# Transformer stack with a routed expert layer: second list's table ahead of the capacity search, pass results copied by ScalarE, GpSimd's steps half a pass later

### Which function is being tuned?

```python
logits = jnp.einsum('td,ed->te', h, router_weight)              # 4096 tokens, 8 experts
probs = jax.nn.softmax(logits, axis=-1)
topk_probs, selected = jax.lax.top_k(probs, 2)                  # weights, normed to sum 1
capacity = math.ceil(1.25 * 8192 / 8)                           # 1280 rows per expert, by weight
keep = slot < capacity
pre  = jnp.einsum('ech,edh->ecd', expert_inputs, ff_pre_act_weight)   # 128 -> 512
gate = jnp.einsum('ech,edh->ecd', expert_inputs, gate_weight)
expert_out = jnp.einsum('ecd,ehd->ech', pre * jax.nn.silu(gate), ff_post_act_weight)
out = jnp.zeros((T, DMODEL)).at[st].add(eo_flat[dispatch] * kept_w[:, None])
```

### What does the change do?

The first list's passes are put in another order: all 24 wide ones, then all 7 narrow ones. The copy of a pass's result out of PSUM goes from VectorE to ScalarE, same place in the list. GpSimd's parts of `ln`, `chosen`, `place` and `rows_at` become kinds of their own (`ln_`, `choose`, `pick`, `number`), which `route` and `list_rows` place half a pass behind VectorE's parts. A scatter unit stands in every second pass instead of every pass. The second list's table stands between the routing and the search; `lines` is cut in two (`lines`, `rows_of`) and works with one comparison and differences of the table's columns (`more_at`) where it had two comparisons and a subtraction.

By the code the steps now stand at: route from 2.0 (`ln`) to 5.1 (`choose`); `table` 6.1, `spans` 7.0, `lines` 7.1, `rows_of` 8.0; `weigh` 8.1; search at 9.0 to 23.1; scatters of batch 6 at 4.1, 6.1, 8.1, 10.1 and of batch 7 at 14.1, 16.1, 18.1, 20.1; `locate` 22.1; `keep` to `share` at 27.0 to 28.1. Passes 24 to 30 are the narrow ones.

```diff
-    for h, widths in ((0, [256] * 22 + [128, 128, 256] * 2 + [128] * 3), (1, [256] + [128, 256] * 7)):
+    for h, widths in ((0, [256] * PAIRS[0] + [128] * SINGLES), (1, [256] + [128, 256] * SINGLES)):
...
+    EMPTIED["place"] = ("place_", "pick")
+    EMPTIED.update({"ln": ("ln_",), "chosen": ("choose",), "rows_at": ("number",)})
...
     def list_rows(b):
-        add("place", b)
-        yield
-        yield
-        add("rows_at", b)
-        yield
+        fill("place", b)
+        fill("place_", b)
+        yield
+        fill("pick", b)
+        yield
+        fill("rows_at", b)
+        yield
+        fill("number", b)
         yield
         for t in range(4):
             add("scatter", b, t)
-            yield
-            yield
+            for _ in range(4):
+                yield
...
         yield from route(NB - 1)
         now["chosen"] = True
+        while now["half"] == 0:
+            yield
+        yield from table(1)
         yield from capacity()
...
         yield from list_rows(NB - 1)
-        yield from table(1)
+        add("locate", 1)
+        yield
...
+        def outward(p):                       # now in scalar_program
+            i, w = p % 2, PASSES[p][1]
+            ACTE.wait_ge(*s_out.at(p))
+            if p >= 2:
+                ACTE.wait_ge(*a_eo[i].at(p // 2))
+            S.copy(eo[i][:, 0:w], po[i][:, 0:w]).then_inc(*s_eo.inc(p))
...
         def lines(h):
-            V.tensor_tensor(grid[0], t, end[:, None, :].broadcast_to(wide), ALU.is_ge)
-            V.tensor_tensor(grid[1], t, base[:, None, :].broadcast_to(wide), ALU.is_ge).then_inc(*c_dve.inc())
-            after()
-            V.tensor_tensor(grid[1], grid[1], grid[0], ALU.subtract).then_inc(*c_dve.inc())
-            for n, what in enumerate((c_wrow, place_, last)):
+            V.tensor_tensor(grids(h)[1], c_pass[:, 0:nch, None].broadcast_to(wide), base[:, None, :].broadcast_to(wide),
+                            ALU.is_ge).then_inc(*c_dve.inc())
+            summed(h, 0, c_wrow)              # a product and a sum each
+            summed(h, 1, more_at[:, 0])
+
+        def rows_of(h):
+            summed(h, 2, more_at[:, 1])
```

More of the change, by code:

```diff
@@ L152, in route @@
     def route(b):
-        add("ln", "r", b)
+        fill("ln", "r", b)
+        yield
+        fill("ln_", "r", b)
         yield
@@ L164, in route @@
         yield
-        add("chosen", "r", b)
+        fill("chosen", "r", b)
+        yield
+        fill("choose", "r", b)
         add("ahead", b)
@@ L178, in list_rows @@
             add("scatter", b, t)
-            yield
-            yield
+            for _ in range(4):
+                yield
     def table(h):
-        for kind in ("table", "spans", "lines", "locate"):
+        for kind in ("table", "spans", "lines", "rows_of"):
             add(kind, h)
@@ L228, in behind @@
             if b == NB - 1:
-                if at in (7, 10, 13):
-                    add({7: "spans", 10: "lines", 13: "locate"}[at], 0)
+                if at in (7, 9, 10, 13):
+                    add({7: "spans", 9: "lines", 10: "rows_of", 13: "locate"}[at], 0)
                 for n, (kind, when) in enumerate(((k, w) for k, w in zip(("weights", "rows") * 4,
@@ L332, in last_batch @@
         now["chosen"] = True
+        while now["half"] == 0:
+            yield
+        yield from table(1)
         yield from capacity()
     def last_lists():
-        for _ in range(7):
+        for _ in range(5):
             yield
@@ L647, in program @@
     tab = sb("tab", [128, 3, COLS[0]])
+    more_at = sb("more_at", [128, 2, 16])
     work = [re_[:, :, :, :].rearrange("p a e t -> p (a e t)"), sb("work1", [128, 2 * 16 * COLS[1] + 64])[:, :]]
@@ L814, in program @@
     s_sidx = Signal(nc, "row_index", of("rows_at"))
-    s_tab = Signal(nc, "table", of("lines"))
+    s_tab = Signal(nc, "table", of("rows_of"))
     s_xet = Signal(nc, "rows_turned", of("xturn"))
@@ L1578, in scalar_program @@
                 "shift_": shift, "exp": exp_, "take": take, "at_": at, "rturn_": rturn, "lexp": logits, "place_": place,
-                "xturn": xturn, "hidden": hidden, "turn1": turn1, "v1": v1_, "heads": heads, "warm": warm_,
+                "xturn": xturn, "hidden": hidden, "outward": outward, "turn1": turn1, "v1": v1_, "heads": heads, "warm": warm_,
                 "exp1": exp1, "turnp": turnp, "values": values, "rturn1": rturn1, "gate": gate,
@@ L1854, in spans @@
             after()
-            V.tensor_scalar(further, further, float(PAIRS[h]), 128.0, ALU.add, ALU.mult).then_inc(*c_dve.inc())
-        def lines(h):
-            nch, n2 = COLS[h], 2 * PAIRS[h]
[L1860 to L1864, removed]
-            after()
-            V.tensor_tensor(grid[0], t, end[:, None, :].broadcast_to(wide), ALU.is_ge)
-            V.tensor_tensor(grid[1], t, base[:, None, :].broadcast_to(wide), ALU.is_ge).then_inc(*c_dve.inc())
-            after()
-            V.tensor_tensor(grid[1], grid[1], grid[0], ALU.subtract).then_inc(*c_dve.inc())
-            for n, what in enumerate((c_wrow, place_, last)):
[L1871 to L1874, removed]
@@ new lines, in spans, with grids @@
+            V.tensor_scalar(further, further, float(PAIRS[h]), 128.0, ALU.add, ALU.mult)
+            both = table8[h][:, 2:4].rearrange("p n k e -> p n (k e)")
+            V.tensor_copy(more_at[:, :, 0:1], both[:, :, 0:1])
+            V.tensor_tensor(more_at[:, :, 1:16], both[:, :, 1:16], both[:, :, 0:15], ALU.subtract).then_inc(*c_dve.inc())
+        def grids(h):
+            n = 16 * COLS[h]
+            return [work[h][:, n * a:n * a + n].rearrange("p (c e) -> p c e", e=16) for a in range(2)]
@@ new lines, in summed @@
+        def summed(h, n, what):
+            nch = COLS[h]
+            wide = [128, nch, 16]
+            after()
+            V.tensor_tensor(grids(h)[0], grids(h)[1], what[:, None, :].broadcast_to(wide),
+                            ALU.mult).then_inc(*c_dve.inc())
+            after()
+            V.tensor_reduce(tab[:, n, 0:nch], grids(h)[0], AX.X, ALU.add).then_inc(*c_dve.inc())
+        def lines(h):
+            nch = COLS[h]
+            base = table8[h][:, 1].rearrange("p k e -> p (k e)")
+            wide = [128, nch, 16]
+            V.tensor_tensor(grids(h)[1], c_pass[:, 0:nch, None].broadcast_to(wide), base[:, None, :].broadcast_to(wide),
+                            ALU.is_ge).then_inc(*c_dve.inc())
+            summed(h, 0, c_wrow)
+            summed(h, 1, more_at[:, 0])
@@ L1916, in hidden @@
             V.tensor_tensor(hT[p % 2][f][:, 0:w], pg[f][:, 0:w], sg[f][:, 0:w], ALU.mult).then_inc(*s_hm.inc(p, f))
[L1918 to L1923, removed]
         tau, cnt, hit = (rs8[:, 8 * n:8 * n + 8] for n in range(3))
@@ L2117, in vector_program @@
                 "bias": bias, "top": top, "chosen": chosen, "place_": place, "rows_at": rows_at, "table_": table,
-                "spans": spans, "lines": lines, "locate": locate, "hidden": hidden, "outward": outward, "weigh": weigh, "try": try_, "count": count,
+                "spans": spans, "lines": lines, "rows_of": rows_of, "locate": locate, "hidden": hidden, "weigh": weigh, "try": try_, "count": count,
                 "hit": hit_, "over": over_, "more": more, "tied": tied, "keep": keep, "back": back, "share": share, "combine": combine,
@@ L2354, in pool_program @@
         begin()
-        mine = {"ln": ln, "ln2": ln2, "bias_x": bias_x, "zero": zero, "consts": consts, "ones": ones, "stack": stack, "parts": parts,
-                "land": land, "chosen": chosen, "ahead": ahead,
-                "place_": place, "rows_at": rows_at, "scatter": scatter, "rows": rows, "weights": weights,
+        mine = {"ln_": ln, "ln2": ln2, "bias_x": bias_x, "zero": zero, "consts": consts, "ones": ones, "stack": stack, "parts": parts,
+                "land": land, "choose": chosen, "ahead": ahead,
+                "pick": place, "number": rows_at, "scatter": scatter, "rows": rows, "weights": weights,
                 "fetch": fetch, "norm": norm, "gate2": gate2}
@@ L2402, in layout @@
         [row(np.arange(31)), 128 * row(np.arange(55)) + p, p, row(np.tile([0] + [1] * 7, 4)), row(128 * np.arange(24)),
-         row(128 * np.tile(np.arange(E), 2))]
+         row([0] + [128] * 7 + [-896] + [128] * 7)]
         + [row(LIST[h] * np.arange(E)) for h in range(2)]
```

1 line of the change is left out of this document (removed).

### Where does the old version spend its time?

How to read it: one execution, slowest core, us unless ns; L and a number is a source line. 1 busy time by engine, 2 the same in 40 slices (tenths; PEclk the granted TensorE clock), 3 DMA queues, 4 the chain that set the end, 5 groups by cost and what they waited for, 6 DMA issues and landing times.

```text
span 1651.1 us, 27349 instructions
## 1 busy us (share of the span) xinstructions
PE 1523.4 (92%) x9224; PEld 920.3 (56%) x9224; DVE 1103.1 (67%) x3527; ACT 955.8 (58%) x2515; POOL 748.9 (45%) x1249
## 2 busy tenths in 40 slices
PE   4789999999899888998899999999999999999998
PEld 1333333433335777987456565655556565657776
DVE  6778988898883567734666767677676767673322
ACT  2367777777774322322575757577675757674333
POOL 6313444544444673565363636355453644342222
PEclk8699999999987989999999999999999999999999
DMA  6476645664524455765000000000000000000000
GB/s 119 71 174 99 116 118 104 120 116 117 98 69 136 143 167 163 226 207 159 6 14 2 14 1 12 3 8 8 4 11 1 14 1 1 1 1 2 19 14 20
DMA packets 71391, 110.47 MB, mean 67 GB/s; under 512 B 18506, under 2 KB 38988, under 8 KB 71244
## 3 DMA queue, kind: packets, MB, share of 16 engines
q0 software_dynamic: 33952, 67.69, 19.0%
q1 hardware_dynamic: 36864, 40.24, 7.8%
q10 hardware_dynamic: 436, 0.79, 0.2%
HBM read 69.45 MB, written 39.32 MB: 66 GB/s over the span
## 4 chain that ended last, share of the span: by engine, by line
PE 58%; DVE 17%; ACT 10%; DMA 5%; issue 4%; POOL 4%; another core or an unknown queue 1%; ACTq 0%; SPq 0%; POOLq 0%; DVEq 0%
PE bank L1293 6%; ACT ar L1528 5%; PE pS L1260 5%; DVE mx L1705 5%; PE bank L1273 4%; PE bank L1103 4%; PE bank L1302 4%; DMA dm<-xT 3%; PE pS L1179 3%; PE pS L1074 3%; PE pS L1180 3%; PE bank L1193 3%; PE bank L1230 3%; PE bank L1245 3%; PE bank L1355 3%
## 5 line engine op out<-in xcount | busy, mean ns | idle before, releaser
L2345 POOL TENSOR_SCALAR ar<-ar,rd 128x512 f32<-128x512 f32 (+3 forms) x512 | 263.9, 535 | 312.9 <-DVE rd L2071 308.1
L1528 ACT ACTIVATE ar<-ar,nm 128x512 f32<-128x512 f32 (+3 forms) x512 | 284.9, 558 | 168.9 <-DVE nm L2062 168.7
L1705 DVE TENSOR_REDUCE mx<-pS 128x1 f32<-128x512 f32 x512 | 323.0, 681 | 58.0 <-PE pS L1074 57.4
L2062 DVE CUSTOM_DVE_ANT_0 ar<-pS,maskf 128x512 f32<-128x512 f32 (+3 forms) x512 | 228.2, 483 | 14.5 <-PE pS L1260 12.6
L1445 ACT ACTIVATE ar<-bank 128x512 f32<-128x512 f32 x342 | 196.7, 598 | 68.8 <-PE bank L1094 63.3
L1074 PE MATMUL pS<-all_r 64*128 64x512 f32 x512 | 215.8, 495 | 12.6 <-DVE mx L1705 7.8
L1273 PE MATMUL bank<-identr,all_r 128*128 128x128 f32 x1280 | 200.5, 286 | 11.5 <-ACT ar L1538 6.8
L1273 PEld LDWEIGHTS bank<-identr,all_r 128*128 128x128 f32 x1280 | 132.7, 142 | 112.6 <-issue 79.9
L1074 PEld LDWEIGHTS pS<-all_r 64*128 64x128 f32 x512 | 92.1, 197 | 156.8 <-DVE mx L1705 142.5
L1260 PE MATMUL pS<-ar 64*128 64x512 f32 (+3 forms) x1024 | 172.7, 456 | 0.0
L1094 PE MATMUL bank<-all_r 64*128 64x512 f32 x342 | 152.8, 487 | 9.4 <-DMA all_r<-dm 8.7
(11 more groups left out here) (290 smaller groups left out, 2886.2 us busy)
## 6 DMA issues: line engine op xcount, KB each, us to landing
rows_in<-zrow SPq DMA_DIRECT2D x16, 1024.0 KB, 4.2
all_r<-dk POOLq DMA_DIRECT2D x28, 256.0 KB
dk<-xT SPq DMA_DIRECT2D x21, 256.0 KB, 3.1
dq<-xT SPq DMA_DIRECT2D x16, 256.0 KB, 2.8
rows_out<-ar SPq DMA_DIRECT2D x32, 128.0 KB
all_r<-dq POOLq DMA_DIRECT2D x14, 288.0 KB
all_r<-dq POOLq DMA_DIRECT2D x14, 256.0 KB
x<-in_x SPq DMA_DIRECT2D x8, 256.0 KB, 5.9
```

The costliest lines, as they stand in the source:

```text
L1528: S.activation(p, p, ACT.Exp, bias=nm1[:, c:c + 1], scale=-1.0, accum_out=den1[:, c:c + 1]).then_inc(*s_e1.inc(u, a))
L1705: V.tensor_reduce(mx[Gr % 2][:, col:col + 1], bS[n % 3], AX.X, ALU.max, negate=True).then_inc(*s_mx.inc(Gr, c))
L2062: V.tensor_tensor_reduce(pr_[pi][:, 0:w], pS[u % 2][:, 512 * a:512 * a + w], maskf[:, 512 - w:512], -0.125, 3e38, ALU.add, ALU.min, accum_ ...
L2345: G.tensor_scalar(p, p, rd1[:, c + a:c + a + 1], 1.0, ALU.mult, ALU.mult).then_inc(*s_p1.inc(u, a))
```

### How fast was the old version?

| | us |
|---|---|
| median of three runs | 1656.02 (1653.06 to 1657.25) |
| profiled execution | 1652.45 |
| its span | 1651.1 |
| mean granted TensorE clock | 0.961 of full speed |
| TensorE busy in the span | 1523.4 (92%) |
| VectorE, ScalarE, GpSimd busy | 1103.1, 955.8, 748.9 |

### Faster or slower?

Faster: a run takes 1.1% less time than it did.

| | before | after |
|---|---|---|
| median of four runs (us) | 1654.54 (1646.16 to 1657.25) | 1634.35 (1629.96 to 1639.19) |
| ratio, 95% interval | | 0.9887 (0.9841 to 0.9934) |
| profiled execution, span | 1652.45, 1651.1 | 1639.19, 1637.8 |
| mean granted clock | 0.961 | 0.977 |

A forecast was written before the change was run, and what follows sets the result against it. TensorE was taken as the bound where undisturbed, losing 27.9 us to late signals and VectorE's table. Passes 0 to 23 at 140.6 us, narrow passes 25.9 and second list 86.1 + 1.5 gave a 17.3 us gain: 1639, range 1624 to 1654.

The forecast's parts named there:

- the narrow passes: Seven narrow passes in a row at the end of the first list: 3.7 us each, 25.9 us (21.9 to 31.4).
- the second list: Stretch from pass 31 to the stage's end: 86.1 us plus 1.5 for the copy on ScalarE.
- Passes 0 to 23: The wide passes: 42.5 + 16 x 5.63 + 7 + 1 = 140.6 us, to 655.8.
- The signs named: Pass 20 some 20 us earlier, no TensorE waits for VectorE's sum, weights-request pauses, prompt Silus, pass 31 at 678 to 687.
- Scatters: Scatters every second pass let GpSimd keep up; two dense passes stay, costing 7 us (bounds 0 and 19.0).
- first rival: TensorE's late signals are not GpSimd's doing, so 19.0 us stays instead of 7: 1651 us; chance 0.15.
- second rival: GpSimd stays dense for longer, scatter passes +20.5 us and narrow ones +5.5: 1665 us; chance 0.09.
- Table ahead of the search: VectorE's table work moves from passes 15 to 17 to 6.1 to 8.0, costing 1 us (bounds 0 and 5).
- GpSimd's parts half a pass later: Waits of 4.6 us in ln and 2.3 in chosen go in part; about 2 us of ln's stays.
- The sum of the bounds: Forecast's range 1624 to 1648 us: -7 - 1 - 4 - 3 below, +9 above.
- ScalarE's copy: Result copy moved off VectorE: covered in wide passes, +1.5 us in the second list (bounds -5.7 and +5.1).
- third rival: ScalarE held by the copy, whose 20.5 us lateness delays Silu: 1659.5 us, no change; chance 0.06.

The follow-up runs named there:

- v1: The changed kernel with the eight fetches of batch 1's results placed behind the last pass in the list; median 1635.45 us, ratio 0.9898.
- v2: As v1, and batch 0's eight fetches placed one a pass from pass 33 to 40, each combine some passes behind; median 1634.65 us, ratio 0.9896.
- w1: The changed kernel with GpSimd's eight fetches of batch 1 held by a wait for the last pass's outward; median 1629.62 us, ratio 0.9862.
- w2: The changed kernel with batch 1's eight fetches each held for one more TensorE signal of passes 43 to 45; median 1634.16 us, ratio 0.9882.
- u1: The changed kernel with its scatter units in every pass again; median 1647.86 us, ratio 0.9955 to before.
- m1: The kernel before without the eight scatter DMAs of batch 7; one run, 1636.25 us.
- m2: The kernel before with each of batch 7's eight scatter DMAs replaced by GpSimd computing of the same length; one run, 1642.19 us.
- u3: The changed kernel with the second list's table back beside the search, at passes 15.1 to 17.1; median 1637.32 us, ratio 0.9896.
- u2: The changed kernel with the pass results copied by VectorE again; median 1635.77 us, ratio 0.9886.
- u4: The changed kernel with the old order of the first list's passes; median 1633.69 us, ratio 0.9875.

### Why was the prediction right?

The forecast was 1639, the median 1634.35; on the profiled execution's scale 1635.2 against 1639.19. So the median lies 5 us below and the profile 4 us above: the closeness is within the scatter, and the steps have to be judged one by one. The 4 us of the profile are the narrow passes (+1.4), the second list (+1.2), the rest (+1.3) and a start 0.5 later, less 0.5 in passes 0 to 23. By steps:

- **Passes 0 to 23**: 140.6 us predicted, 140.1 measured; pass 24 at 655.87 for 655.8. The 7 us left for dense passes are there, 40.9 - 6 x 5.63 = 7.1 in passes 8 to 13, where batch 6's scatters, choose and ahead meet. Passes 14 to 23 ran at 56.6 / 10 = 5.66 each. To hit the sum to 0.5 us was luck: v1, v2, w1 and w2 are the same program up to there and took 142.2 to 145.0. All four lost 1.6 to 2.5 us in passes 20 and 21, beside GpSimd without a pause of its own (in v1 from 619.60 to 641.5).
- **The signs named**: pass 20 came 19.9 us earlier (20 named), the table's waits went, one weights request in two waits over 1 us, and in passes 12 to 21 only two Silus came more than 1 us after product and ScalarE were both ready (1.79 in pass 15, 1.09 in pass 21). Pass 31 started at 683.2, within the 678 to 687 named.
- **Scatters**: u1 (6.7 to 11.6 us back in passes 0 to 23, 13.5 on the median) shows that their spacing carries most of the gain, and m1 and m2 show that it is the requests. This refutes the first rival, late signals that are not GpSimd's doing. One part of the prediction's reading does not hold: the signals do not wait for GpSimd to stop. In the earlier trace rows Silu starts at 604.97 and in u1 at 601.10 while requests go on, and in after the bunch at 762 comes 2.3 us behind the last request. The Trainium skill (TensorE: Matmul & The Clock Gate, "The cost: per-tile semaphore tail") counts some 26 ns for each signal; u1's Silu 4.65 us behind its product, and m2's 0.04 us, do not fit a fixed price per signal. The pauses at the weights requests were the point from which the second rival, GpSimd dense for longer, was to decide; they are there in after, whose passes 14 to 23 lose nothing; the four profiles above, whose pauses are up to 12 to 24 us apart there, show a little of that rival.
- **Table ahead of the search**: passes 0 to 7 took 42.6 us for 42.4 before, so it costs about nothing there (1 us counted; profiles without it there scatter from 42.3 to 44.0); u3 puts 4 to 5 us on its old place. The working's halves of lines, 2.2 and 1.7, are 0.4 more than its 4.29 - 0.8; nothing hangs on it.
- **Mis-sized**: the narrow passes took 27.3 us for 25.9, but 25.3 to 27.3 in the eight kernels with this order; the second list 88.4 for 87.2 (85.7 + 1.5), but 84.5 and 85.8 in u3 and u1, so the 1.5 for the copy does not show. GpSimd's parts half a pass later took 1.7 us off the waits, where about 4.9 of 6.9 was meant to go: chosen's wait did not shrink (2.5 for 2.3). These miss by 1 to 3 us each. The sum of the bounds has a slip: below, it takes 3 us for the copy, whose own bound of -5.7 stands 7.2 under the 1.5 counted, and above, the copy's 3.6 are left out.
- **ScalarE's copy**: the third rival is out, since no wait of TensorE is listed in passes 14 to 23 of after, and the 20.5 us of unnamed idle time simply moved along with the copy. Some Silus do stand behind a late copy there (the copy at 639.06, Silu at 639.33, 1.21 us behind its product), without a loss. But the copy and the new order, two of the parts, bring nothing (u2, u4).

### What carries over to other kernels?

Where several engines start at the same instant on work whose producer the trace shows as long done, look at what another engine did just before: here it was a long run of indirect DMAs on GpSimd. Spread such requests, or hold them by a wait so that the engine pauses, rather than move them in a list that the engine runs ahead of. Check in the trace that an edit moved what it was to move, before its theory is judged. Where several profiles hold the same stretch, compare with all of them: against after alone the paced fetches seemed worth 9 us, against u1 and u3 too 5 to 7.

### What was not expected of the hardware?

While GpSimd issues indirect DMAs back to back (most take 0.95 to 1.0 us, 0.30 between), signals of TensorE that other engines wait for can come out singly and late: ScalarE's next four steps in u1, all of them of products shown as done, start at 596.84, 598.27, 601.10 and 604.65, 1.4 to 3.6 us apart, where Silus beside a GpSimd that pauses take 0.86 us from one to the next (w2, pass 45: 754.30, 755.16, 756.02). TensorE's own matmuls can start late as well (after, 758 to 762); since the ends of matmuls are modelled, the traces do not tell a late signal from late work. Computing of the same length on GpSimd does not do it (m2).

Unbroken requests alone are not enough. In after itself eight run without a pause from 615.52 to 626.08, and the seven Silus from 616.19 to 624.25 beside them start 0.04 us behind their products:

```profile
616.78 1.00 POOL L2310 DMA_INDIRECT rows_in<-xs,sidx  x1 [0.30 <-issue]
...
624.25 0.38 ACT L1494 ACTIVATE ar<-pS 128x256 f32<-128x256 f32 x1 [0.48 <-PE pS L1190]
625.13 0.95 POOL L2325 DMA_INDIRECT ar<-rows_in,ridx  x1 [0.30 <-issue]
```

In u1 the run goes on from 588.27 and Silus are on time until 592.98; in v1 it goes on from 619.60 and they are on time until 632.81. And w1's eight, from 761.66 to 771.3, run beside the next stage, whose consumers of TensorE start at the same distances as in w2, where no request runs after 761.05 (first copy 1.22 and 1.23 us behind the start of its product). How long a run must be, what else must come with it and why TensorE or its signals are held, no run here settles.
